# Expert layer: routing, base projection and norm joined in one stage, with two token tiles of the base projection ahead of the routing's transposes

## The edit

The two blocks become one, `residual_norm`'s, which takes two more functions (`first_tensor`, `first_scalar`) that run at the head of TensorE's and ScalarE's streams; VectorE's routing becomes its `prepare`. The routing's projections go to banks 4 to 7 (columns 0 to 135) and the transposes to columns 256 to 383 of the same banks. TensorE issues the base projections of token tiles 0 and 1 after the routing's projections and ahead of the transposes; tiles 2 and 3 come after them. The semaphores `hwT_ready` and `res_ready` take the place of the boundary between the blocks. GpSimd's iota and the mixer's splits are in the same block too. VectorE's routing operations and their order stay as they were.

```diff
 def residual_norm(nc, m, ps, name, branch, residual, produce=None, out_dram=None, parts=False,
-                  prepare=None, loads=None, splits=None, with_stats=False):
+                  prepare=None, loads=None, splits=None, with_stats=False, first_tensor=None, first_scalar=None):
...
         @block.tensor
         def _(pe):
+            if first_tensor is not None:
+                first_tensor(pe)
             if produce is not None:
...
         @block.scalar
         def _(act):
-
+            if first_scalar is not None:
+                first_scalar(act)
             act.wait_ge(var_ready, 1)
...
-        with nc.Block() as block:
-            @block.tensor
-            def _(pe):
-                pe.wait_ge(m.ld_ffn, 64)
-                for i in range(TT):
-                    project(pe, ps[:, i, 0:NHR + NE], m.xT, i, m.war, KD).then_inc(projected, 1)
-                for i in range(TT):
-                    pe.wait_ge(hw_ready, i + 1)
-                    pe.transpose(ps[:, 4 + i, 0:P], hw[:, i], m.ident[:]).then_inc(turned, 1)
...
+        res_ready, hwT_ready = sem("res_ready"), sem("hwT_ready")
+        routed = lambda i: ps[:, 4 + i, 0:NHR + NE]
+
+        BASE_FIRST = 2
+
+        def base(pe, i):
             for k in range(KD):
                 pe.matmul(ps[:, i], m.xT[:, k, i * P:(i + 1) * P], m.wbase[:, k], start=(k == 0), stop=False)
+
+        def route_and_base(pe):
+            pe.wait_ge(m.ld_ffn, 64)
+            for i in range(TT):
+                project(pe, routed(i), m.xT, i, m.war, KD).then_inc(projected, 1)
+            for i in range(BASE_FIRST):
+                base(pe, i)
+            for i in range(TT):
+                pe.wait_ge(hw_ready, i + 1)
+                pe.transpose(ps[:, 4 + i, S:S + P], hw[:, i], m.ident[:]).then_inc(turned, 1)
+
+        def produce(pe, i):
+            if i >= BASE_FIRST:
+                base(pe, i)
+            pe.wait_ge(hwT_ready, i + 1)
             return pe.matmul(ps[:, i], hwT[:, i * P:(i + 1) * P], m.wlb[:], start=False, stop=True)
-        residual_norm(nc, m, ps, "ln2", lambda i: ps[:, i], res, produce, parts=True,
-                      splits=lambda pool: start_mixer_splits(pool, m, s))
+
+        def weigh_experts(act):
+            act.wait_ge(diff_ready, 1)
+            act.activation(e[:], top[:, :, 0:2], ACT.Exp).then_inc(exped, 1)
+            for i in range(TT):
+                act.wait_ge(turned, i + 1)
+                act.activation(hwT[:, i * P:(i + 1) * P], ps[:, 4 + i, S:S + P], ACT.Copy).then_inc(hwT_ready, 1)
+
+        def route(dve):
...
+            dve.wait_ge(res_ready, TT)
+
+        def splits(pool):
+            pool.iota(iota[:], [[1, NE]], base=0, channel_multiplier=0,
+                      allow_small_or_imprecise_dtypes=True).then_inc(iota_ready, 1)
+            start_mixer_splits(pool, m, s)
+        residual_norm(nc, m, ps, "ln2", lambda i: ps[:, i], res, produce, parts=True, prepare=route,
+                      splits=splits, first_tensor=route_and_base, first_scalar=weigh_experts)
```

More of the change, by code:

```diff
@@ L731, in produce @@
-        def produce(pe, i):
+        res_ready, hwT_ready = sem("res_ready"), sem("hwT_ready")
+        routed = lambda i: ps[:, 4 + i, 0:NHR + NE]
+        BASE_FIRST = 2
+        def base(pe, i):
             for k in range(KD):
                 pe.matmul(ps[:, i], m.xT[:, k, i * P:(i + 1) * P], m.wbase[:, k], start=(k == 0), stop=False)
-            return pe.matmul(ps[:, i], hwT[:, i * P:(i + 1) * P], m.wlb[:], start=False, stop=True)
-        residual_norm(nc, m, ps, "ln2", lambda i: ps[:, i], res, produce, parts=True,
-                      splits=lambda pool: start_mixer_splits(pool, m, s))
+        def route_and_base(pe):
[7 more added lines that the diff above has]
+                pe.transpose(ps[:, 4 + i, S:S + P], hw[:, i], m.ident[:]).then_inc(turned, 1)
@@ new lines, in route @@
+        def route(dve):
+            dve.wait_ge(m.ld_ffn, 64)
+            for i in range(TT):
+                dve.tensor_tensor(res[:, i], m.x[:, i], m.bbase[:], ALU.add).then_inc(res_ready, 1)
+            for i in range(TT):
+                dve.wait_ge(projected, i + 1)
+                dve.tensor_copy(logit[:, i], routed(i)[:, NHR:NHR + NE]).then_inc(logit_ready, 1)
+            for i in range(TT):
+                dve.wait_ge(logit_ready, i + 1)
+                dve.max(top[:, i], logit[:, i]).then_inc(top_ready, 1)
+            for i in range(TT):
+                dve.wait_ge(top_ready, i + 1)
+                dve.max_index(idx[:, i], top[:, i], logit[:, i]).then_inc(idx_ready, 1)
+            dve.wait_ge(idx_ready, TT)
+            dve.tensor_copy(idxf[:], idx[:]).then_inc(idxf_ready, 1)
+            dve.tensor_copy(den[:], top[:, :, 0]).then_inc(den_ready, 1)
+            dve.wait_ge(den_ready, 1)
+            dve.tensor_tensor(top[:, :, 0:2], top[:, :, 0:2], den[:].unsqueeze(2).to_broadcast([P, TT, 2]),
+                              ALU.subtract).then_inc(diff_ready, 1)
+            dve.wait_ge(iota_ready, 1)
+            dve.wait_ge(idxf_ready, 1)
+            for j in range(2):
+                dve.tensor_tensor(pick[:, :, j], iota[:].unsqueeze(1).to_broadcast([P, TT, NE]),
+                                  idxf[:, :, j:j + 1].to_broadcast([P, TT, NE]), ALU.is_equal).then_inc(picked, 1)
+            dve.wait_ge(exped, 1)
+            dve.tensor_reduce(den[:], e[:], AX.X, ALU.add).then_inc(den_ready, 1)
+            dve.wait_ge(den_ready, 2)
+            dve.reciprocal(rden[:], den[:]).then_inc(rden_ready, 1)
+            dve.wait_ge(picked, 2)
+            for j in range(2):
+                dve.tensor_tensor(pick[:, :, j], pick[:, :, j], e[:, :, j:j + 1].to_broadcast([P, TT, NE]),
+                                  ALU.mult).then_inc(picked, 1)
+            dve.wait_ge(picked, 4)
+            dve.tensor_tensor(w[:], pick[:, :, 0], pick[:, :, 1], ALU.add).then_inc(w_ready, 1)
+            dve.wait_ge(w_ready, 1)
+            dve.wait_ge(rden_ready, 1)
+            dve.tensor_tensor(w[:], w[:], rden[:].unsqueeze(2).to_broadcast([P, TT, NE]), ALU.mult).then_inc(w_ready, 1)
+            dve.wait_ge(w_ready, 2)
+            dve.tensor_scalar(w[:], w[:], 2.0, None, ALU.mult).then_inc(w_ready, 1)
+            dve.wait_ge(w_ready, 3)
+            for i in range(TT):
+                dve.tensor_tensor(hw[:, i].rearrange("p (e r) -> p e r", e=NE),
+                                  routed(i)[:, 0:NHR].rearrange("p (e r) -> p e r", e=NE),
+                                  w[:, i].unsqueeze(2).to_broadcast([P, NE, RANK]), ALU.mult).then_inc(hw_ready, 1)
+            dve.wait_ge(res_ready, TT)
```

## What the kernel has to compute

```python
logits = xf @ W_router.T                          # 512 tokens x 8 experts
probs = softmax(logits)
topk_p, topk_i = top_k(probs, 2)
topk_p = topk_p / sum(topk_p)
w = sum(one_hot(topk_i) * topk_p[..., None])      # weight of each expert, per token
h = einsum('td,erd->ter', xf, lora_A)             # 8 experts x rank 16 = 128 numbers a token
lora_out = einsum('ter,eor,te->to', h, lora_B, w) * 2.0
ffn = xf @ W_base.T + b_base + lora_out
x = layernorm(x + ffn)
```

## The kernel as it stood

| | before |
|---|---|
| median of 3 runs | 1367.52 us (1365.23 to 1367.83) |
| the profiled execution's own time | 1364.88 us |
| its span in the trace | 1363.1 us |
| mean granted TensorE clock | 0.946 |
| PE busy (matmul) | 1206.0 us, 88% |
| DVE busy | 855.4 us, 63% |
| POOL busy | 728.6 us, 53% |
| ACT busy | 681.8 us, 50% |

### Its profile

The page is one execution under the profiler, slowest core; times in us unless marked ns, Lnnn a source line. Parts: engine busy times, 40 slices in busy tenths (PEclk is TensorE's granted clock), DMA queues, the critical chain, the costliest instruction groups (busy, mean ns, idle before and its releaser), DMA issues. The chain is left out here.

```text
span 1363.1 us, 20189 instructions
## 1 busy us (share of the span) xinstructions
PE 1206.0 (88%) x6044; PEld 890.2 (65%) x6044; DVE 855.4 (63%) x1532; ACT 681.8 (50%) x1451; POOL 728.6 (53%) x613
## 2 busy tenths in 40 slices
PE   7899867598999999999965999999999999999834
PEld 4455434366777777777753777777777777877624
DVE  2677363667668667777567656565655565655586
ACT  0555200156364373473612757575756666666523
POOL 0000004594696696876235857575757575756250
PEclk9899788799999999999976999999999999999957
DMA  9100000121221221121005102020102020200000
GB/s 356 48 0 0 0 1 0 31 62 47 70 69 65 74 69 62 54 85 54 0 31 202 46 8 70 8 69 8 69 8 69 8 69 8 69 0 31 0 35 31
DMA packets 29474, 67.72 MB, mean 50 GB/s; under 512 B 4800, under 2 KB 6528, under 8 KB 26880
## 3 DMA queue, kind: packets, MB, share of 16 engines
q1 hardware_dynamic: 27856, 64.51, 14.2%
q10 hardware_dynamic: 1584, 2.79, 0.6%
HBM read 66.04 MB, written 1.25 MB: 49 GB/s over the span
## 5 line engine op out<-in xcount | busy, mean ns | idle before, releaser
L76 PE MATMUL ps<-xT_hi,mx_win_hi 128*128 128x512 f32 x320 | 136.6, 427 | 0.0
L1175 DVE SCALAR_TENSOR_TENSOR mx_xc<-ps,mx_convw,mx_xc 128x510 f32<-128x510 f32 x144 | 107.2, 745 | 42.6 <-ACT mx_xc L1093 29.8
L77 PE MATMUL ps<-xT_rest,mx_win_hi 128*128 128x512 f32 x320 | 126.7, 396 | 0.0
L78 PE MATMUL ps<-xT_hi,mx_win_rest 128*128 128x512 f32 x320 | 126.6, 396 | 0.0
L1660 DVE CUSTOM_DVE_ANT_0 xa_neg<-ps,xa_nmask 128x512 f32<-128x512 f32 x128 | 88.2, 689 | 59.3 <-PE ps L78 56.9
L93 POOL TENSOR_TENSOR mx_win_rest<-mx_win,mx_win_hi 128x512 fp32r<-128x512 f32 x80 | 116.8, 1461 | 6.3
L1576 ACT ACTIVATE xa_prob<-xa_neg,xa_nmax 128x512 f32<-128x512 f32 x128 | 92.6, 723 | 52.7 <-DVE xa_nmax L1660 52.3
L91 POOL TENSOR_TENSOR mx_win_hi<-mx_win,zero 128x512 fp32r<-128x512 f32 x80 | 91.1, 1138 | 44.9 <-DMA mx_win<-in_win 24.8
L1643 DVE TENSOR_TENSOR xa_neg_rest<-xa_neg,xa_sq_hi 128x512 fp32r<-128x512 f32 x48 | 51.1, 1065 | 82.7 <-ACT xa_sq_hi L1561 82.7
L1673 DVE TENSOR_TENSOR xa_probT_rest<-ps,xa_probT_hi 128x512 fp32r<-128x512 f32 x128 | 87.5, 684 | 14.4 <-ACT xa_probT_hi L1586 13.9
L1100 ACT ACTIVATE mx_decay<-ps,mx_ncum_tok 128x256 f32<-128x256 f32 (+1 forms) x256 | 85.8, 428 | 3.5 <-PE ps L944 3.5
(11 more groups left out here) (290 smaller groups left out, 3421.6 us busy)
## 6 DMA issues: line engine op xcount, KB each, us to landing
mx_win<-in_win SPq DMA_DIRECT2D x80, 256.0 KB, 2.6
xa_win<-in_xwin SPq DMA_DIRECT2D x48, 256.0 KB, 2.6
mx_wout<-in_wout SPq DMA_DIRECT2D x8, 1024.0 KB, 4.7
xa_wout<-in_xwout SPq DMA_DIRECT2D x8, 1024.0 KB, 4.8
ctx<-in_ctx SPq DMA_DIRECT2D x1, 2048.0 KB, 13.9
xa_ctxT<-in_ctxT SPq DMA_DIRECT2D x2, 1024.0 KB, 7.7
wqkv<-in_wqkv ACTq DMA_DIRECT2D x4, 384.0 KB, 7.3
xT<-in_xT SPq DMA_DIRECT2D x4, 256.0 KB, 7.4
```

The lines of the kernel that those rows point to most:

```text
L76: pe.matmul(out, a_hi, b_hi, start=start and n == 0, stop=False)
L77: pe.matmul(out, a_hi, b_lo, start=False, stop=False)
L78: last = pe.matmul(out, a_lo, b_hi, start=False, stop=stop and n == len(terms) - 1)
L1175: dve.scalar_tensor_tensor(out=acc[:, :, n:], in0=src[:, :, 0:S - n], scalar=s.convw[:, bass.ds(g, 1), j, KC - 1 - n], in1=acc[:, :, n:], ...
```

## Expected

TensorE was taken to set the stretch's end: from 211.2 us, four tiles 17.2, transposes 0.92 and first copy 0.6 us end at 229.9 against 235.2 us, 5.3 us less. Predicted 1362.0 us, range 1359.2 to 1364.8 us.

## Measured

New time over old: 0.9978, so close to no change.

The changed kernel takes 1362.29 us (median of 22 runs, 1356.31 to 1366.40); beside it the kernel before took 1365.65 us (22 runs). The ratio of the runs is 0.9978, 95% interval 0.9969 to 0.9986: by it the kernel is faster by 3.0 us, between 1.9 and 4.2 us (the two medians lie 3.4 us apart). The profiled execution of the changed kernel itself took 1365.17 us (span 1362.9 us), one of the longest of its runs, so the two spans say nothing of the gain. What can be compared is the stage. I count it from the routing's first matmul to the first operation of the mixer (the ScalarE row on `dt_A`): 205.31 to 245.19 us before, 39.88 us; 206.32 to 242.75 us after, 36.43 us. That is 3.45 us less.

What follows compares the result with a forecast made beforehand.

Steps and rivals of the forecast that it cites:

- the sum: TensorE from 211.2 us: four tiles 17.2, transposes 0.92, first copy 0.6 us; ends at 229.9 against 235.2 us, 5.3 less.
- TensorE goes on without a gap: After the routing's projections end at 211.2 us, TensorE would no longer wait for VectorE's expert weights.
- the early tiles cost the later price: The two early base tiles were expected at a later tile's 3.60 us, not the first tile's 5.36 us.
- the mean of 0.84: TensorE's average clock in the stretch with the routing, read before the change; later on it was 1.00.
- the rival: Clock stays lower under the early tiles: their 16 records cost some 7 us more, leaving about 1368 us; no separate chance.
- VectorE's chain is done by 215.1 us: VectorE's expert-weight work in the routing would end before the two early base tiles end near 218 us.
- 3 us of slack: Claimed margin between VectorE's routing chain, done by 215.1 us, and the early base tiles' end near 218 us.
- the splits start earlier and are not waited for: GpSimd's splits for the mixer would start some 10 us earlier, with nothing in this stretch waiting for them.
- the terms for tiles, transposes and first copy: TensorE's time after 211.2 us: four tiles 17.2 us, transposes 0.92 us, first copy the product waits for 0.6 us.

## Looking back

### Why the prediction was right in direction and too high in size

The main cause of the gain: two of the four base tiles run while VectorE works out the expert weights. With them, and with GpSimd's splits held back, the stage (from the routing's first matmul to the mixer's first operation) fell from 39.88 to 34.10 us; with the blocks joined and the splits held back, but no base tile early, it took 39.50 us. So the early tiles bring 5.4 us of the stage. The rows of these two runs add up to it: the wait of 3.39 us ahead of the transposes is filled, the first base tile no longer takes 5.29 us where a later one takes 3.60 us (1.69 us), and the transposes take 0.60 us for 0.92 us. The changed kernel keeps only part of that, because the joined block also lets GpSimd split the mixer's weights during the routing: its stage took 36.43 us in one execution and 35.63 us in another, 2.3 and 1.5 us more than with the splits held back. The whole kernel gained 3.0 us, between 1.9 and 4.2 us.

- *1362.0 us was predicted, and 1362.29 us measured.* The nearness owes something to chance. I took 5.5 us (the sum gives 5.3) off 1367.52 us, the median of three runs; in 22 runs the kernel before had a median of 1365.65 us. Measured side by side, the gain was 3.0 us. The direction was right, the size too high.

- *TensorE goes on without a gap, and the early tiles cost the later price.* The second half held. The 16 early records took 7.03 us, 0.44 us each, where the first tile of the kernel before took 5.36 us for eight, 0.67 us each. The granted clock was 1.00 (the 2.4 GHz level) from 224 to 236 us in both kernels, as the prediction had read. Shorter stretches say why: in both kernels the clock was 1.00 from 210 to 216 us, so the mean of 0.84 that the prediction went by hides a clock that was already at the full level when the early tiles were to start. In the kernel before, TensorE then idled for 3.40 us ahead of the transposes and for 0.61 us behind them, and the clock was down to 0.52 from 216 to 219 us, under the first base tile; in the changed one the early tiles follow the routing's projections directly, and it stayed at 1.00. So the rival, tiles at the lower level costing 7 us more, didn't occur. The gap did not close, though: TensorE waited 2.46 us ahead of the transposes.

- *VectorE's chain is done by 215.1 us and has 3 us of slack; the splits start earlier and are not waited for.* This is the step that failed: it took VectorE's chain to last as long as before with GpSimd's splits beside it. No semaphore waits for the splits, but VectorE does, inside its own operations. The start of the weighted results moved from 8.9 us after the stage's start to 14.6 us: 5.6 us later, which ate the slack and left the 2.46 us wait. Operations of 0.17 to 0.19 us took 0.95 to 1.22 us and ended with the GpSimd operation under way; the four additions into `lora_res` took 5.26 us in place of 2.50 us, hidden behind the projections. With the splits held back they took 2.50 us again and the wait was gone, while the base tiles ran on beside them. With the splits early and no base tile early the weighted results began 13.6 us after the stage's start, TensorE idled 8.34 us, and the kernel took 1369.85 us against 1363.59 us for the kernel before.

- *The sum: the last product with lora_B ends 24.6 us after the stage's start (229.9 less 205.3), 5.3 us earlier than before.* With the splits held back it ended after 23.9 us (229.02 less 205.17), so the terms for tiles, transposes and first copy were together 0.8 us too long: the transposes took 0.60 us for 0.92 us, and the first product began 0.04 us after them, not 0.6 us. In the changed kernel it ended after 26.2 us (232.48 less 206.32). What the sum lacked was the 2.46 us wait, for which it had no term.

The Trainium skill, "SBUF — State Buffer", section "Who interferes with whom", says that VectorE and GpSimd share a port pair as an exclusive lock held for a whole instruction, and that a VectorE operation with two SBUF inputs contends with a GpSimd instruction that reads SBUF. The traces agree: 0.17 us became 1.22 us for an operation of 128 x 8 numbers, while the product with one input in PSUM stayed at 282 ns. The scaling and the CAST, which read one input each, waited too (0.95 and 0.78 us); the rule for two inputs does not cover them. By that section the routing's small operations were at risk as soon as the splits moved beside them; the prediction did not ask which engines share what.

Open: the whole-kernel gains do not equal the stage's. With the splits held back the stage is 5.8 us shorter, and the kernel was 3.5 us faster on one chip and 5.0 us on another (intervals 1.9 to 5.2 and 3.3 to 6.7 us). With the splits early and no early tile the stage is 3.7 us longer and the kernel 6.3 us slower (4.2 to 8.3). In the profiled executions the span outside the stage shows no such pattern: 1323.2 us before, 1326.5 and 1323.3 us in the changed kernel, 1322.4 and 1322.3 us with the splits held back, 1322.8 us with the splits early and no early tile, 1321.6 us with the splits held back and no early tile. It varies by up to 4.9 us, as much as the gain, and is not longer where the stage is longer. The runs don't settle whether the later stages add something or the spread of the runs, 5 to 13 us from lowest to highest, does.

### What to carry to other kernels

When two blocks are joined, look at every engine that is set free earlier, also the one that nothing waits for: here GpSimd's splits moved into the routing and cost 1.5 to 2.3 us of a gain of 5.8 us in the stage. A chain of many tiny VectorE operations is a poor neighbour for long GpSimd operations: here most of those with two inputs in SBUF waited for the end of one. One wait that starts the splits after the chain gave the stage that time back. A mean clock over a stretch can hide both levels; shorter stretches show which one holds where the moved work will run. And where medians are taken from three runs with a spread of 2.6 us, a gain of 3 us is better judged by the ratio of many runs and the stage's length, not by the new time alone.

### What the runs showed of the hardware that was not expected

- A VectorE operation of 0.17 to 0.2 us, with two inputs in SBUF, took up to 1.22 us beside back-to-back GpSimd operations of 1.03 to 1.32 us. GpSimd's next operation began before VectorE's following one (219.76 and 219.88 us), so the wait came again for the next one.
- Which operations wait is a matter of moments. The addition of the two picks took 0.19 us in the changed kernel's first trace, beginning as a GpSimd operation had just ended, and 0.92 us with the base tiles moved back; TensorE's wait was 2.46 us in one execution of the changed kernel and 1.22 us in another.
- The stretch goes both ways. Beside the 128 x 512 additions into `lora_res` GpSimd's first split operation took 1.43 us, and 1.04 us without them.
- RECIPROCAL kept its 178 ns beside a running GpSimd operation, and the product with an input in PSUM its 282 ns.
